# The experts' second product and the last normalisation, with channels on the partitions

**Trace summary.** How to read it: one execution, slowest core, us unless ns; L and a number is a source line. 1 busy time by engine, 2 the same in 40 slices (tenths; PEclk the granted TensorE clock), 3 DMA queues, 4 the chain that set the end, 5 groups by cost and what they waited for, 6 DMA issues and landing times.

```text
span 48.1 us, 950 instructions
## 1 busy us (share of the span) xinstructions
PE 41.0 (85%) x280; PEld 30.8 (64%) x283; DVE 31.3 (65%) x157; ACT 27.4 (57%) x76; POOL 9.0 (19%) x33
## 2 busy tenths in 40 slices
PE   3999999999999599989989999899899899990000
PEld 1328566999995566956879967734447788990000
DVE  1106159696789991971874898574577938799910
ACT  0906736899670643396596703396439698477300
POOL 5400010000031000000000450360662600035600
PEclk9999999999999999999999999999999999955555
DMA  0399793000000000000000000000000000000132
GB/s 0 123 368 254 264 377 124 0 0 0 0 14 0 0 0 7 0 0 0 0 0 0 0 0 0 0 14 0 0 7 0 0 0 0 0 0 0 55 101 69
DMA packets 1301, 2.14 MB, mean 44 GB/s; under 512 B 144, under 2 KB 656, under 8 KB 1296
## 3 DMA queue, kind: packets, MB, share of 16 engines
q1 hardware_dynamic: 1152, 1.82, 11.0%
q10 hardware_dynamic: 144, 0.26, 1.6%
HBM read 1.82 MB, written 0.26 MB: 43 GB/s over the span
## 4 chain that ended last, share of the span: by engine, by line
PE 72%; DVE 11%; ACT 4%; issue 4%; DVEq 2%
PE bankA L819 13%; PE bankA L795 9%; PE bankB L810 7%; PE bankA L788 7%; PE bankB L788 7%; PE bankB L966 6%; PE bankA L955 5%; ACT probs L352 4%; PE bankB L801 3%; DVE neg_max L469 3%; PE bankB L874 2%; PE bankB L972 2%; DVE outs L746 2%; DVEq L249 2%; PE bankA L847 1%
## 5 line engine op out<-in xcount | busy, mean ns | idle before, releaser
L352 ACT ACTIVATE probs<-bankA,neg_max 128x256 f32<-128x256 f32 x16 | 6.7, 478 | 2.8 <-DVE neg_max L469 2.7
L819 PE MATMUL bankA<-vals,probsT 128*128 128x65 f32 x64 | 8.2, 275 | 0.0
L819 PEld LDWEIGHTS bankA<-vals,probsT 128*128 128x128 f32 x64 | 7.7, 191 | 0.2
L469 DVE TENSOR_REDUCE neg_max<-bankA 128x2 f32<-128x512 f32 x8 | 5.2, 684 | 2.9 <-PE bankA L795 2.9
L788 PE MATMUL bankA<-const-bfloat16-1.0 128*128 128x512 bf16 x18 | 5.7, 463 | 0.8 <-PEq L1037 0.8
L357 ACT ACTIVATE probsT<-bankB 128x512 f32<-128x512 f32 x8 | 4.9, 607 | 1.0 <-PE bankB L810 0.8
L810 PE MATMUL bankB<-ident,probs 128*128 128x128 f32 x32 | 5.0, 278 | 0.4 <-ACT probs L352 0.2
L293 POOL TENSOR_TENSOR cent<-tok,mv 128x256 f32<-128x256 f32 x2 | 1.2, 617 | 19.3 <-DVE mv L492 19.3
L810 PEld LDWEIGHTS bankB<-ident,probs 128*128 128x128 f32 x32 | 3.6, 145 | 1.0 <-ACT probs L352 0.7
L966 PE MATMUL bankB<-w2s,hact 128*128 128x64 f32 x28 | 3.7, 280 | 0.2 <-issue 0.2
L788 PEld LDWEIGHTS bankA<-const-bfloat16-1.0 128*128 128x128 bf16 x18 | 1.8, 111 | 2.8 <-issue 1.8
(11 more groups left out here) (138 smaller groups left out, 75.2 us busy)
## 6 DMA issues: line engine op xcount, KB each, us to landing
w<-in_w SPq DMA_DIRECT2D x1, 512.0 KB, 6.0
gx<-in_gx SPq DMA_DIRECT2D x1, 352.0 KB, 3.4
l<-in_l SPq DMA_DIRECT2D x1, 329.0 KB, 5.2
w2b<-in_w SPq DMA_DIRECT2D x1, 260.0 KB, 6.1
x<-in_x ACTq DMA_DIRECT2D x1, 256.0 KB, 2.7
out<-outs SPq DMA_DIRECT2D x2, 64.0 KB, 1.8
out<-outs SPq DMA_DIRECT2D x1, 128.0 KB, 1.8
l<-in_l SPq DMA_DIRECT2D x1, 64.0 KB, 2.4
```

What stands on the lines that cost most here:

```text
L352: nc.scalar.activation(probs[:, l, b, h], scores(b)[:, h], ACT.Exp, bias=neg_max[:, l, b, h:h + 1]).then_inc(probs_done, 1)
L469: nc.vector.tensor_reduce(neg_max[:, l, b], scores(b), AX_X, ALU.max, negate=True).then_inc(max_done, 1)
L819: mm = nc.tensor.matmul(attn(b)[:, h], probsT[:, l, b, kh, h * P:(h + 1) * P], vals[:, l, p, i, kh], start=kh == 0, stop=kh == HALVES - 1)
```

**Old kernel.**

| | us |
|---|---|
| device time, median of 3 runs | 50.71 (50.54 to 53.09) |
| the profiled execution's own time | 50.3 |
| its span | 48.1 |
| PE busy | 41.0 (85%) |
| PEld (weight load) busy | 30.8 (64%) |
| DVE busy | 31.3 (65%) |
| ACT busy | 27.4 (57%) |
| POOL busy | 9.0 (19%) |

**Task.**

```python
t = t + ffn(ln_t(t))                       # ln_t: layer norm over the channels, no gain
# inside ffn, x is ln_t(t):
logits = mean(x, axis=1) @ Wr + br
rw = softmax(logits)                       # then scaled by capacity, softmax again
top_w, top_i = top_k(rw, 2)
top_w = softmax(top_w)
h = gelu(x @ W1[e] + b1[e])                # for the two chosen experts
out = sum(top_w[e] * (h @ W2[e] + b2[e]))
out = layer_norm(out + x, gamma, beta)     # over the 64 channels, eps 1e-5
```

**Patch.** The second product has the scaled weights `w2s` (128 x 64) stationary and the activations (256 columns) moving, and writes 64 channels of one image on half of the partitions. The residual is added by TensorE (`carry`, an identity matmul on `ztT`), and so is the bias. The mean over the channels is removed from the weights and biases ahead of time (`w2c`, `b2c`), so that what is mixed has mean zero. The variance comes from squares that VectorE makes and TensorE sums over the channels (`square_sum`); the inverse deviation is brought back onto the channel partitions by TensorE (`spread_deviation`). The stream `tok` is transposed too (`transpose_stream`), and ScalarE adds beta as it takes it out of PSUM. The output goes out in this layout. The inner softmax over the eight weights uses Exp instead of Tanh, the table of Gelu is loaded behind it, the second pair's `z` moves from VectorE to GpSimd, its `ztT` copy from VectorE to ScalarE, the router sums `tok` instead of `cent`, with centred router weights, and the counts of `keep_warm` go down.

```diff
-WARM_START, WARM_KEYS, WARM_TOKENS, WARM_NORM, WARM_LOGITS, WARM_ROUTING = 6, 4, 2, 7, 3, 9
-WARM_HIDDEN, WARM_MIX = 3, 1
+WARM_START, WARM_KEYS, WARM_TOKENS, WARM_NORM, WARM_LOGITS, WARM_ROUTING = 6, 4, 2, 4, 3, 8
...
 # SyncE
-            for b in range(PAIR):
-                sp.wait_ge(out_pool, b + 1)
-                sp.dma_start(out_d[:, b], outs[:, b]).then_inc(stored, 16)
-            sp.wait_ge(out_dve, PAIR * HALVES)
-            sp.dma_start(out_d[:, PAIR:B], outs[:, PAIR:B]).then_inc(stored, 16)
+            sp.wait_ge(out_pool, 1)
+            sp.dma_start(out_d[:, 0], outs[:, 0]).then_inc(stored, 16)
+            sp.wait_ge(out_dve, 1)
+            sp.dma_start(out_d[:, 1, 0:P], outs[:, 1, 0:P]).then_inc(stored, 16)
...
 # ScalarE
+            keep_normalised(1)
+            keep_stream(1)
+            act.wait_ge(topn_done, 1)
+            nc.scalar.activation(s_exp[:, :], top[:, :], ACT.Exp, bias=top_neg[:, :],
+                                 accum_out=s_sum[:, :]).then_inc(sexp_done, 1)
             nc.scalar.preload_act_table(ACT.Gelu)
-            act.wait_ge(topn_done, 1)
-            nc.scalar.activation(s_tanh[:, :], top[:, :], ACT.Tanh, scale=-0.5, bias=top_half[:, :]).then_inc(stanh_done, 1)
...
             nc.scalar.preload_act_table_set("natural_log_exp_and_others")
...
+            for p in range(PAIRS):
+                act.wait_ge(sqsum_ready, HALVES * (p + 1))
+                nc.scalar.activation(lnv[:, 2, p], square_sums(p).rearrange("q h i -> q (h i)"), ACT.Ln, scale=1.0 / C,
                                      bias=EPS).then_inc(lnv_done, 1)
+                act.wait_ge(lnv_done, 2 * PAIRS + p + 1)
+                nc.scalar.activation(rstd[:, 2, p], lnv[:, 2, p], ACT.Exp, scale=-0.5).then_inc(rstd_done, 1)
+            act.wait_ge(out_dve, 2)
+            act.dma_start(out_d[:, 1, P:N], outs[:, 1, P:N]).then_inc(stored, 16)
...
 # VectorE, attention stage
+            nc.vector.tensor_reduce(w2m[:, :], w2, AX_X, ALU.add, negate=True).then_inc(w2m_done, 1)
...
 # VectorE, after the weights are scaled
+            def keep_mixed(p, at):
+                dve.wait_ge(y_ready, p + 1)
+                nc.vector.tensor_copy(res[:, p, at], mixed(p)[:, at]).then_inc(res_done, 1)
+            def square(p, at, kept):
+                dve.wait_ge(res_done, kept)
+                nc.vector.tensor_tensor(squares[:, p, at], res[:, p, at], res[:, p, at], ALU.mult).then_inc(squares_done, 1)
+            def scale(p, at, spread, deviations):
+                dve.wait_ge(dev_ready, spread)
+                nc.vector.scalar_tensor_tensor(scaled[:, p, at], res[:, p, at], gamma, deviations, ALU.mult,
+                                               ALU.mult).then_inc(scaled_done, 1)
+            first, second = slice(0, P), slice(P, N)
+            keep_mixed(0, slice(0, N))
+            square(0, slice(0, N), 1)
+            keep_mixed(1, first)
+            keep_mixed(1, second)
+            square(1, first, 2)
+            square(1, second, 3)
+            scale(0, slice(0, N), 2, bankA[2][:, 0:N])
+            scale(1, first, 3, deviations_ps(1, 0))
+            scale(1, second, 4, deviations_ps(1, 1))
+            dve.wait_ge(tokb_done, 2)
+            for h, at in enumerate((first, second)):
+                dve.wait_ge(scaled_done, h + 2)
+                nc.vector.tensor_tensor(outs[:, 1, at], scaled[:, 1, at], tokbT[:, 1, at], ALU.add).then_inc(out_dve, 1)
...
 # TensorE
+            transpose_stream(0)
             keep_warm(bankB[0], WARM_NORM)
+            transpose_stream(1)
...
+            def carry(p):
+                nc.tensor.matmul(mixed(p), ident[:, :], ztT[:, p], start=True, stop=False)
+            def second_bias(p, stop):
+                pe.wait_ge(b2m_done, 1)
+                return nc.tensor.matmul(mixed(p), b2_mixed[:, PAIR * p:PAIR * (p + 1)].rearrange("e i c -> e (i c)"),
+                                        ones4[:, :], start=False, stop=stop)
+            def mix(p, k):
+                for i in range(PAIR):
+                    b = PAIR * p + i
+                    pe.wait_ge(w2_pool if i else w2_dve, K * p + k + 1)
+                    pe.wait_ge(h_done, PAIR * (K * p + k) + i + 1)
+                    mm = nc.tensor.matmul(mixed(p)[C * i:C * (i + 1)], w2s[:, b, k], hact[:, b, k], start=False,
+                                          stop=p == 1 and k == 1)
+                return mm
+            def square_sum(p, h):
+                nc.tensor.matmul(square_sums(p)[:, h], squares[:, p, h * P:(h + 1) * P], own_half[:, :], start=True,
+                                 stop=True).then_inc(sqsum_ready, 1)
+            def spread_deviation(p):
+                pe.wait_ge(rstd_done, 2 * PAIRS + p + 1)
+                for h in range(HALVES):
+                    for i in range(PAIR):
+                        at = PAIR * h + i
+                        mm = nc.tensor.matmul(deviations_ps(p, h)[C * i:C * (i + 1)],
+                                              rstd[:, 2, p, at:at + 1].to_broadcast([P, C]), ident[:, :], start=True,
+                                              stop=True)
+                    mm.then_inc(dev_ready, 1)
             hidden(0)
-            keep_warm(bankB[1], WARM_HIDDEN)
...
             hidden(1)
-            keep_warm(bankB[1], WARM_MIX)
-            mix(0)
...
-            mix(1)
-            mix(2)
-            pe.wait_ge(zb_done, 1)
-            mix(3)
+            carry(0)
+            mix(0, 0)
+            pe.wait_ge(wt_step, 2)
+            carry(1)
+            mix(0, 1)
+            second_bias(0, True).then_inc(y_ready, 1)
+            mix(1, 0)
+            second_bias(1, False)
+            pe.wait_ge(squares_done, 1)
+            square_sum(0, 0)
+            square_sum(0, 1)
+            mix(1, 1).then_inc(y_ready, 1)
+            for h in range(HALVES):
+                pe.wait_ge(squares_done, h + 2)
+                square_sum(1, h)
+            spread_deviation(0)
+            spread_deviation(1)
```

More of the change, by code:

```diff
@@ L60 @@
 GX, GX_W = columns(wce1T=PAIR * HID, wce2=P, xt=B * N * C // P)
-L1, L1_W = columns(wqT=P, wkT=P, wvT=P, bq=1, bk=1, wr=E, br=E, b2=C, bv=C, gamma=C, beta=C)
+L1, L1_W = columns(wqT=P, wkT=P, wvT=P, bq=1, bk=1, wr=E, br=E, b2=C, bv=C, gamma=1, beta=1)
 W2, W2_W = columns(w2=E * C, b1T=E)
-WARM_START, WARM_KEYS, WARM_TOKENS, WARM_NORM, WARM_LOGITS, WARM_ROUTING = 6, 4, 2, 7, 3, 9
-WARM_HIDDEN, WARM_MIX = 3, 1
+WARM_START, WARM_KEYS, WARM_TOKENS, WARM_NORM, WARM_LOGITS, WARM_ROUTING = 6, 4, 2, 4, 3, 8
 def build(nc, x_d, l0_d, gx_d, l1_d, w1_d, w2_d, out_d):
@@ L116, in build @@
         tok = sb("tok", [P, 2, PAIRS, HALVES, PAIR, C])
-        tokb = sb("tokb", [P, PAIRS, HALVES, PAIR, C])
-        stats = sb("stats", [P, 3, PAIRS, HALVES, PAIR, 6])
-        mv = sb("mv", [P, 3, PAIRS, HALVES * PAIR, 2])
+        tokbT = sb("tokbT", [P, PAIRS, N])
+        stats = sb("stats", [P, 2, PAIRS, HALVES, PAIR, 6])
+        mv = sb("mv", [P, 2, PAIRS, HALVES * PAIR, 2])
         lnv = sb("lnv", [P, 3, PAIRS, HALVES * PAIR])
@@ L126, in build @@
         ztT = sb("ztT", [P, PAIRS, N])
+        per_c = sb("per_c", [C, P])
+        w2m = sb("w2m", [F, E])
+        w2n = sb("w2n", [F, E])
+        w2c = sb("w2c", [F, E, C])
+        b2m = sb("b2m", [E, 1])
+        b2c = sb("b2c", [E, C])
         own_half = sb("own_half", [P, PAIR])
@@ L138, in build @@
         top_id = sb("top_id", [B, E], U32)
[L139 to L143, removed]
+        top_neg = sb("top_neg", [B, 1])
+        s_exp = sb("s_exp", [B, E])
         s_sum = sb("s_sum", [B, 1])
@@ L158, in build @@
         hact = sb("hact", [F, B, K, N])
[L159 to L165, removed]
+        res = sb("res", [P, PAIRS, N])
+        squares = sb("squares", [P, PAIRS, N])
+        scaled = sb("scaled", [P, PAIRS, N])
+        outs = sb("outs", [P, PAIRS, N])
         bankA = [ctx.enter_context(nc.psum_tensor(f"bankA{b}", [P, 512], F32)) for b in range(B)]
@@ L187, in zT_ps, with first_ps, tokT_ps, mixed @@
             return bankB[PAIR * p][:, 0:N]
[L189 to L194, removed]
+        def first_ps(b, k):
+            p, i = b // PAIR, b % PAIR
+            if p == 0:
+                return bankA[PAIR * k + i][:, 0:N]
+            return bankB[1 + 2 * i][:, 0:N] if k == 0 else bankA[i][:, N:2 * N]
+        def tokT_ps(p):
+            return bankB[2 * p + 1][:, 0:N]
+        def mixed(p):
+            return bankB[2 * p][:, 0:N]
+        def square_sums(p):
+            return bankA[2 + p][:, N:N + HALVES * PAIR].rearrange("q (h i) -> q h i", h=HALVES)
+        def deviations_ps(p, h):
+            return bankA[1 if (p, h) == (1, 1) else 2 + p][:, h * P:(h + 1) * P]
         def zsum_ps(p):
@@ L226, in build @@
             "rmax_done rt_step topv_done topn_done top_done wt_step sw_done widiag_done wi_kept b2m_done")
[L227 to L232, removed]
```

(154 more changed lines are left out.)

131 lines of the change are left out of this document (25 added, 106 removed).

**Outcome.** New time over old: 1.0217, so slower.

The changed kernel took 51.53 us (median of 4, 51.34 to 51.63), the kernel before 50.89 us beside it. The ratio, of fast runs alone, is 1.0217 with a 95% interval of 1.0164 to 1.027; the two medians as they stand give 1.013, because one of the four runs of the kernel before took 53.09 us. All four times of the changed kernel lie above the other three of the kernel before (50.54, 50.71 and 51.07), so it was slower beyond the noise, but whether by more than 2% is not settled. The profiled execution took 51.34 us with a span of 49.3 us, against 48.1 before.

A forecast was written before the change was run, and what follows sets the result against it. TensorE was taken to set the pace after the routing. Savings of 1.6 and 0.7, less 0.4 and 1.4, gave 0.5 us; about 0.6 more from gelus made 1.1, so 49.6 us, range 48.5 to 51.2.

The forecast's parts named there:

- The start of the second product: Wait before the second product: about 0.7 us earlier, 0.4 taken back, about 0.6 more from earlier gelus.
- the shorter softmax and the dropped warming matmuls: Routing: the weights' softmax loses several VectorE steps and three warming matmuls go, saving about 0.7 us.
- the table load and the transposes: Ahead of the second product: Gelu table load behind the Exp and added stream transposing take back 0.4 us.
- GELUs per expert: Ahead of and between mixes: gelus starting per expert, not per pair, stop being waited for, saving about 0.6 us.
- The second product: TensorE's mix stretch: half as many matmuls, 8 instead of 16, take 3.9 us instead of 5.5, saving 1.6.
- the two carries: Second product: eight matmuls with two carries and two biases come to 3.4 us, from 0.28 per 256-column matmul.
- the second product would no longer end at the half clock: End of the second product: a further 0.5 us saved, already counted inside the 5.5.
- The tail: From the last mix to the last store: 3.9 us against 2.50, so 1.4 lost.
- the other side: Rival in the tail: half clock makes 20 late instructions 0.12 us longer each, giving 51.8 us; chance of slower 0.12.
- the spreading: Tail: bringing the deviation back takes 1.3 us, partly beside the copies, squares, sums, Ln and Exp.
- scaling and adding: Last step of the tail, after the spreading: 0.9 us.

The follow-up runs named there:

- the routing part alone: Kernel before with Exp inner softmax summed by ScalarE, Gelu table loaded behind it, no warming matmuls between the hidden products; 49.47 us, ratio 0.9848.

**Why the prediction was wrong.**

The prediction was 49.6 us, between 48.5 and 51.2, with a chance of 0.54 for faster. The kernel took 51.53 us and was slower by 2.2% (1.6 to 2.7%) in the ratio. The main cause of the slowdown is the new tail: from the last matmul of the second product to the last store it took 4.65 us, against 2.50 before. Squares summed on TensorE and the deviation spread back over the channels by TensorE put 2.92 us of matmuls there, at a granted clock of 0.50, where the old tail had 0.01 us. The forecast itself missed the span by 2.3 us, and there the largest part, 1.7 us, is the second product, 0.75 is the tail, and 0.13 at the start went the other way.

- **The start of the second product.** I gave 0.7 us for the shorter softmax and the dropped warming matmuls, took off 0.4 for the table load and the transposes, and added 0.6 for GELUs per expert: 0.9 earlier. Measured was 1.03 (37.85 to 36.82 us). The sum was near, the split was not. With the softmax part and the dropped warming matmuls alone in the kernel before, the mix started 0.79 us earlier, of which 0.61 after the start of the first product, and the kernel took 49.47 us, 0.9848 of before: twice the 0.3 net that I gave this part. From the start of the first product to the mix the whole change saved 0.80 us (3.44 to 2.64), so about 0.2 is left for the order of the GELUs, which I had priced at 0.6. That two errors made up for each other is luck.
- **The second product.** I said 3.9 us instead of 5.5. It took 5.61. This is the step that failed most. The failing term is the price of its full-width matmuls: I gave the two carries (the residual, added by an identity matmul) and the two biases the 0.28 us of a matmul of the first product, whose weights fill half of the array's rows and which come in pairs, one for each half. The two half-width matmuls of a mix step together took 0.58 us, near the 0.28 each that I used, but a carry or a bias took 0.62 each, and there are four: 1.36 us more than I gave. The kernel before had a row for this, a full-width matmul of 256 columns behind another at 0.43 us; the price by that row is 0.15 above mine, and the other 0.19 comes with standing between half-width ones. The last mix step lost 0.2 to the clock, although I had said that the second product would no longer end at the half clock. With both carries moved to VectorE, into the instruction that reads the sum from PSUM anyway, this stretch took 3.98 us and the kernel 49.72. Two mix steps back to back took 1.01 us, 0.15 less than two with a full-width matmul between them. The Trainium skill, in "TensorEngine Tiling (Array Packing)", section "Key Properties", says that a change of tiling mode drains TensorE; by that rule each carry and bias pays at both edges, and the trace agrees with these 0.15 us. The weight path was idle for 0.33 to 0.39 us ahead of each carry, each bias and the first three mix steps, but not ahead of the last mix step, so this bears the rule out only in part.
- **The tail.** I said 3.9 us against 2.50. In an execution of the same kernel that held the clock at 1.0 it was 3.78, so the total was right for the full clock; in the traced run of the result it was 4.65. The terms of the total were not: of the spreading, given as 1.3, only 0.61 lay on the chain there, and scaling and adding up to the last store, given as 0.9, took 1.8. So the agreement was in part luck. The step that failed is the clock, which the sum took for granted. The way in which I saw the time end on the other side, at 51.8 us, was the fall of the clock ahead of the late sums and the spreading, at 0.12 us for each of 20 instructions. That is what happened, at a smaller price: the sums took 1.01 us instead of 0.61 and the spreading 1.93 instead of about 1.2, and the tail 0.87 more. The error was its chance, set at 0.12, though the rows of before showed the clock falling at 42.2 us, ahead of where the new sums would come.
- **Clock and structure apart.** On one chip the changed kernel took 50.16 and 50.20 us with the clock held and 51.85 and 51.97 us with it fallen, while the kernel before took 50.07 to 51.07. So with the clock held the change is level with before, and the executions with the fall are slower. Even then nothing is won: 1.1 us at the start and 0.1 in the second product go into 1.28 us more of tail. Without the spreading, its output not normalised, the kernel took 49.81 us, and from the end of the second product to the end of the span its trace has 4.89 us against 5.98 at the same clock with the spreading. With the first pair's spreading put ahead of the second pair's sums the kernel took 50.50 us, level with before. With four warming matmuls ahead of the tail the clock held past 45 us, but they cost 1.08 us of TensorE's time and the kernel took 51.53 again.

Why the clock falls in one execution at 42 us and in another after 45 us is not shown. With four warming matmuls all four executions had a mean clock of 0.959 or more, but without any, two variants held it past 45.5 us on the same chip, and the same source held it in two executions and lost it in six. The Trainium skill, in "TensorE: Matmul & The Clock Gate", section "What's actually happening", says that the monitor's window runs freely and does not start with the kernel. By that rule the clock of the same code can fall early or late, and the executions agree; that the phase of that window is the reason was not tested.

**What to carry to other kernels.**

Count what a new layout puts behind the last large matmul: a reduction and a broadcast on TensorE come there as small matmuls, each behind VectorE and ScalarE, and they run at the clock that is left. Price a matmul by rows of its own array shape, full or half, and add the change of shape; an addition that another engine can make while it empties PSUM should not be a matmul. And when a change has independent parts, time them apart: here the routing part alone gave 1.5% (0.3 to 2.8%), which the new tail then hid.

**What the runs showed of the hardware.**

The same instructions ended 1.7 us apart on one chip (50.2 and 51.9 us). Mean granted clocks of 0.998 and 0.938 go with the two; the traces of one execution of each kind (the one at the low clock is that of the result, mean 0.925) account for 1.2 us, of which 1.1 lies in the last mix step and the tail. The mean alone does not order the times: with the carries on VectorE the execution at 0.998 took 49.96 us and those at 0.942 to 0.949 took 49.70 to 49.73.

In the eight traces the clock fell to 0.50 at 41.6 to 42.2 us (four traces), at 45.2 to 45.8 us (three), or not at all before the end (one). In the kernel before it fell at 42.2 us although TensorE had been busy without a gap since 37.85.

Two matmuls of 256 columns on halves of the output partitions took 0.50 us together in a row of four, and one over the full width took 0.62 between them, with 8 rows of weights as with 128; behind another of its kind it took 0.43. At the clock of 0.50 the spreading ran its 16 instructions in 1.93 us; at 1.0 a half of them took 0.61, and all 1.23.
